# An edge MLP over gathered rows: TensorE's totals ahead of later tiles, biases four tiles ahead, first staging copies ahead of the weights

**Trace summary.** One profiled execution on the slowest core, in us unless ns is written; L12 is line 12 of the kernel. 1 busy time (PEld: TensorE's weight loads), 2 busy tenths in 40 slices (PEclk: granted clock), 3 DMA queues, 4 the chain that ended last, 5 costly groups with the idle time before them and its releaser, 6 DMA issues. The chain is left out here.

```text
span 5035.0 us, 106073 instructions
## 1 busy us (share of the span) xinstructions
PE 3667.9 (73%) x21821; PEld 2571.8 (51%) x21821; DVE 3142.1 (62%) x7890; ACT 2316.4 (46%) x6368; POOL 3097.5 (62%) x3284
## 2 busy tenths in 40 slices
PE   4666666666666666659997577878878787887885
PEld 1333333333333333334555466666666666666664
DVE  4677777777777777752112566666666666666665
ACT  4566666666666666641100244443434344344442
POOL 3377777777777777730000377777777676777771
PEclk9755555555555555559998799999999999999997
DMA  9521222122212221127672344444444444444442
GB/s 322 214 52 26 52 52 52 27 52 52 52 27 52 52 52 48 30 66 303 269 283 86 111 131 117 130 115 126 115 121 120 111 128 111 125 113 114 127 117 62
DMA packets 420668, 543.09 MB, mean 108 GB/s; under 512 B 91660, under 2 KB 353548, under 8 KB 407484
## 3 DMA queue, kind: packets, MB, share of 16 engines
q1 hardware_dynamic: 314988, 374.70, 22.1%
q0 software_dynamic: 105168, 162.77, 14.4%
HBM read 438.34 MB, written 98.81 MB: 107 GB/s over the span
## 5 line engine op out<-in xcount | busy, mean ns | idle before, releaser
L1497 POOL DMA_INDIRECT store<-p_table,store x1612 | 1523.0, 945 | 1210.8 <-ACT store L1420 739.8
L677 POOL DMA_INDIRECT store<-rel_table,store x1612 | 1522.3, 944 | 553.3 <-issue 490.8
L701 PE MATMUL ps<-store 128*65 128x128 f32 x3224 | 1052.3, 437 | 491.9 <-DMA store<-rel_table,store 339.1
L1550 PE MATMUL ps<-arena,ident 128*128 128x128 f32 x3224 | 708.2, 303 | 341.0 <-DVE arena L1654 292.3
L1432 ACT ACTIVATE store<-ps 128x128 f32<-128x128 f32 x1612 | 448.9, 278 | 1071.3 <-PE ps L1560 1005.0
L701 PEld LDWEIGHTS ps<-store 128*65 128x65 f32 x3224 | 496.6, 212 | 863.5 <-DVE arena L751 608.4
L1662 DVE TENSOR_TENSOR arena<-arena,ps 128x128 f32 x1612 | 461.5, 286 | 685.5 <-PE ps L1560 570.7
L641 ACT CAST arena<-ps 128x392 fp8e4<-128x392 f32 x784 | 799.9, 1020 | 0.0
L751 DVE TENSOR_TENSOR arena<-arena,ps 65x128 f32 x1612 | 451.8, 280 | 540.3 <-PE ps L701 415.4
L1550 PEld LDWEIGHTS ps<-arena,ident 128*128 128x128 f32 x3224 | 508.0, 198 | 508.3 <-ACT store L1432 274.1
L639 ACT ACTIVATE arena<-ps,less 128x392 bf16<-128x392 f32 x784 | 460.2, 587 | 635.0 <-PE ps L692 600.4
(11 more groups left out here) (210 smaller groups left out, 3266.3 us busy)
## 6 DMA issues: line engine op xcount, KB each, us to landing
arena<-counts SPq DMA_DIRECT2D x36, 3136.0 KB, 10.3
arena<-q_table SPq DMA_DIRECT2D x1612, 64.0 KB
rel_table<-arena SPq DMA_DIRECT2D x49, 1024.0 KB, 5.9
counts<-arena SPq DMA_DIRECT2D x12, 3136.0 KB
arena<-counts SPq DMA_DIRECT2D x24, 1536.0 KB
store<-rel_table,store POOLq DMA_INDIRECT x1612
store<-p_table,store POOLq DMA_INDIRECT x1612
arena<-in_xT SPq DMA_DIRECT2D x2, 1568.0 KB, 20.5
```

The costliest lines, as they stand in the source:

```text
L677: pool.indirect_dma_start(feat[:, u, 0:D], None, table, bass.IndirectOffsetOnAxis(ap=stage[:, u:u + 1], axis=0)).then_inc(landed[u], 16)
L701: nc.tensor.matmul(m.ps[0:D + 1, u % 3, 0:P], feat[:, u, :], onehot[:, u, :], start=True, stop=True).then_inc(summed, 1)
L1497: pool.indirect_dma_start(feat[:, u, :], None, p_table, bass.IndirectOffsetOnAxis(ap=stage[:, u:u + 1], axis=0)).then_inc(landed[u], 16)
L1550: nc.tensor.matmul(m.ps[:, 4 + (odd + u) % 2, 0:HID], m.ident[:], act_in[:, u % 3, :], start=True, stop=False)
```

**Starting point.**

- median of 3 runs: 5031.73 us (5027.65 to 5033.37)
- profiled execution: 5036.67 us, span 5035.0 us
- busy, whole span: PE 3667.9 us (73%), DVE 3142.1 (62%), GpSimd (POOL) 3097.5 (62%), ACT 2316.4 (46%)
- MLP stage, 3900 to 4900 us, busy of 1000 us: PE 808.57, DVE 651.82, POOL 707.89, ACT 407.99
- granted TensorE clock there: 0.95 of full speed

**Reference program.**

```python
def _L2_gnn_ref(x, edge_index, edge_attr, W1, b1, W2, b2, W_ih, b_ih, W_hh, b_hh):
    src, dst = edge_index
    m = jnp.concatenate([x[src], x[dst], edge_attr], axis=-1)      # 64 + 64 + 1
    m = jax.nn.relu(m @ W1.T + b1) @ W2.T + b2                     # 129 -> 128 -> 64
    aggr = jnp.zeros_like(x).at[dst].add(m)
    gi, gh = aggr @ W_ih.T + b_ih, x @ W_hh.T + b_hh
    ...                                                            # gates r, z and n
    return (1.0 - z) * n + z * x
```

**Patch.** In the steady loop TensorE issues `total` of tile u before `turn` of tile u + 3 and `hide` of tile u + 2, where it came after both. VectorE's `bias` runs four tiles ahead of `add` in place of three, with four buffers in place of three and a wait on the `hidden` of tile g - 4 in place of g - 3 (the count falls from g - 2 to g - 3); a phase of 0 to 3 takes the place of the odd flag, so that buffers rotate by four across iterations of 33 tiles. ScalarE makes the three staging copies of iteration 0 before it waits for the prepared weights.

```diff
-    act_in = take(3 * HID).rearrange("p (k d) -> p k d", k=3)
+    act_in = take(4 * HID).rearrange("p (k d) -> p k d", k=4)
...
-            iteration(2 * k + 1, 1, k, buffer)
-            iteration(2 * k + 2, 0, k, buffer)
+            iteration(2 * k + 1, 1 + 2 * buffer, k, buffer)
+            iteration(2 * k + 2, (2 + 2 * buffer) % 4, k, buffer)
...
+            for h in range(3):
+                restage(0, h)
             act.wait_ge(t.weights_made, 3)
             act.copy(sum_gates, m.ps[:, 6, 0:4 * D]).then_inc(t.weights_made, 1)
             act.copy(degree_gates, m.ps[:, 7, 0:4 * D]).then_inc(t.weights_made, 1)
-            for h in range(3):
-                restage(0, h)
...
-                nc.tensor.matmul(m.ps[:, 4 + (odd + u) % 2, 0:HID], m.ident[:], act_in[:, u % 3, :], start=True, stop=False)
+                nc.tensor.matmul(m.ps[:, 4 + (phase + u) % 2, 0:HID], m.ident[:], act_in[:, (phase + u) % 4, :], start=True, stop=False)
...
                 for u in range(n):
+                    total(i, phase, u)
                     if more or u + 3 < n:
-                        turn(i, odd, u + 3)
+                        turn(i, phase, u + 3)
                     if more or u + 2 < n:
-                        hide(i, odd, u + 2)
-                    total(i, odd, u)
+                        hide(i, phase, u + 2)
...
-                wait(dve, hidden, g - 2)
-                dve.scalar_tensor_tensor(act_in[:, u % 3, :], wc, m.attr[:, bass.ds(g, 1)],
+                wait(dve, hidden, g - 3)
+                dve.scalar_tensor_tensor(act_in[:, (phase + u) % 4, :], wc, m.attr[:, bass.ds(g, 1)],
                                          feat[:, u % RING0, :], op0=ALU.mult, op1=ALU.add).then_inc(biased, 1)
...
-                    if more or u + 3 < n:
-                        bias(i, odd, u + 3)
+                    if more or u + 4 < n:
+                        bias(i, phase, u + 4)
...
-            for u in range(3):
+            for u in range(4):
                 bias(0, 0, u)
```

More of the change, by code:

```diff
@@ L1368, in edge_mlp_and_tail @@
     few = THIRD
-    assert RING0 % few == 0
     words = PER * P // 4
@@ L1420, in restage, with turn @@
                 act.copy(stage[:, h * THIRD:h * THIRD + n], m.src[:, bass.ds(i * RING0 + h * THIRD, n)]).then_inc(staged, 1)
-            def turn(i, odd, u):
+            def turn(i, phase, u):
                 g = i * RING0 + u
@@ L1425, in turn, with relu @@
                 wait(act, hidden, g - 1)
-                act.copy(turned_hot[:, (odd + u) % 2, :], m.ps[:, 2, 0:P]).then_inc(turned, 1)
-            def relu(i, odd, u):
+                act.copy(turned_hot[:, (phase + u) % 2, :], m.ps[:, 2, 0:P]).then_inc(turned, 1)
+            def relu(i, phase, u):
                 g = i * RING0 + u
@@ L1431, in relu @@
                 wait(act, summed, g - 1, ET)
-                act.activation(act_out[:, (odd + u) % 2, :], m.ps[:, 4 + (odd + u) % 2, 0:HID], ACT.Relu).then_inc(activated, 1)
+                act.activation(act_out[:, (phase + u) % 2, :], m.ps[:, 4 + (phase + u) % 2, 0:HID], ACT.Relu).then_inc(activated, 1)
             def tail(k, u, buffer, n, all_added):
@@ L1460, in tail, with iteration @@
                     act.activation(parts[:, 2 * buffer:2 * buffer + n, D:2 * D], rest[:, 0:n, :], ACT.Copy, scale=LOW).then_inc(step, 1)
-            def iteration(i, odd, k, buffer):
+            def iteration(i, phase, k, buffer):
                 n, more = tiles_of(i), not (isinstance(i, int) and i == last)
@@ L1465, in iteration @@
                     if more or u + 3 < n:
-                        turn(i, odd, u + 3)
+                        turn(i, phase, u + 3)
                     if more or u + 2 < n:
-                        relu(i, odd, u + 2)
+                        relu(i, phase, u + 2)
                     if u == 1 and k is not None:
@@ L1472, in iteration @@
                         restage(i + 1, u // THIRD - 1)
-                    if k is not None and not odd:
+                    if k is not None and not phase % 2:
                         tail(k, u, buffer, 2, ET + RING0 * i + LATE)
+            for h in range(3):
+                restage(0, h)
             act.wait_ge(t.weights_made, 3)
@@ L1520, in iteration @@
                                  ).then_inc(fetched[u % THIRD], 16)
-                    if k is not None and u == 2 and not odd:
+                    if k is not None and u == 2 and not phase % 2:
                         if not isinstance(k, int) or k > 1:
@@ L1544, in turn, with hide @@
                 nc.tensor.transpose(m.ps[:, 2, 0:P], onehot[:, u % RING0, :], m.ident[:]).then_inc(spread, 1)
-            def hide(i, odd, u):
+            def hide(i, phase, u):
                 g = i * RING0 + u
@@ L1549, in hide, with total @@
                 pe.wait_ge(biased, g + 1)
-                nc.tensor.matmul(m.ps[:, 4 + (odd + u) % 2, 0:HID], m.ident[:], act_in[:, u % 3, :], start=True, stop=False)
+                nc.tensor.matmul(m.ps[:, 4 + (phase + u) % 2, 0:HID], m.ident[:], act_in[:, (phase + u) % 4, :], start=True, stop=False)
                 pe.wait_ge(turned, g + 1)
                 pe.wait_ge(fetched[u % THIRD], 16 * 3 * i + 16 * (u // THIRD) + 16)
-                nc.tensor.matmul(m.ps[:, 4 + (odd + u) % 2, 0:HID], turned_hot[:, (odd + u) % 2, :], window_q[:, u % THIRD, :],
+                nc.tensor.matmul(m.ps[:, 4 + (phase + u) % 2, 0:HID], turned_hot[:, (phase + u) % 2, :], window_q[:, u % THIRD, :],
                                  start=False, stop=True).then_inc(hidden, 1)
-            def total(i, odd, u):
+            def total(i, phase, u):
                 g = i * RING0 + u
@@ L1559, in total @@
                 pe.wait_ge(activated, g + 1)
-                nc.tensor.matmul(m.ps[:, bank_of[u % 3], 0:P], act_out[:, (odd + u) % 2, :], onehot[:, u, :], start=True,
+                nc.tensor.matmul(m.ps[:, bank_of[u % 3], 0:P], act_out[:, (phase + u) % 2, :], onehot[:, u, :], start=True,
                                  stop=True).then_inc(summed, 1)
@@ L1591, in partial_of, with iteration @@
                 p.then_inc(t.multiplied, 1)
-            def iteration(i, odd, k, buffer):
+            def iteration(i, phase, k, buffer):
                 n, more = tiles_of(i), not (isinstance(i, int) and i == last)
                 for u in range(n):
+                    total(i, phase, u)
                     if more or u + 3 < n:
-                        turn(i, odd, u + 3)
+                        turn(i, phase, u + 3)
                     if more or u + 2 < n:
-                        hide(i, odd, u + 2)
-                    total(i, odd, u)
+                        hide(i, phase, u + 2)
                     if k is not None:
-                        if u == 11 and not odd:
+                        if u == 11 and not phase % 2:
                             new_gates_of(k, 2)
                         if not (isinstance(k, int) and k == 0):
-                            for c in chunks_at(u if odd else RING0 + u):
+                            for c in chunks_at(u if phase % 2 else RING0 + u):
                                 partial_of(k, c, buffer)
@@ L1648, in compare, with bias, add @@
                                   ALU.is_equal).then_inc(compared, 1)
-            def bias(i, odd, u):
+            def bias(i, phase, u):
                 g = i * RING0 + u
                 dve.wait_ge(landed[u % RING0], 16 * (NB if u % RING0 < LAST0 else NB - 1) + 16 * i + 16 * (u // RING0) + 16)
-                wait(dve, hidden, g - 2)
-                dve.scalar_tensor_tensor(act_in[:, u % 3, :], wc, m.attr[:, bass.ds(g, 1)],
+                wait(dve, hidden, g - 3)
+                dve.scalar_tensor_tensor(act_in[:, (phase + u) % 4, :], wc, m.attr[:, bass.ds(g, 1)],
                                          feat[:, u % RING0, :], op0=ALU.mult, op1=ALU.add).then_inc(biased, 1)
-            def add(i, odd, u, base):
+            def add(i, phase, u, base):
                 g = i * RING0 + u
@@ L1732, in iteration @@
                 for u in range(n):
-                    if more or u + 3 < n:
-                        bias(i, odd, u + 3)
+                    if more or u + 4 < n:
+                        bias(i, phase, u + 4)
                     if u % THIRD == 0:
                         bases = load(dve, i * RING0 + u, min(THIRD, n - u))
-                    add(i, odd, u, bases[u % THIRD])
+                    add(i, phase, u, bases[u % THIRD])
                     if u % few == few - 1 and more:
@@ L1740, in iteration @@
                     if k is not None:
-                        if not odd:
+                        if not phase % 2:
                             tail(k, u, 2)
                         if not (isinstance(k, int) and k == 0):
-                            v = u if odd else RING0 + u
+                            v = u if phase % 2 else RING0 + u
```

**After the run.** The kernel now needs 2.5% less time.

| | before | changed |
|---|---|---|
| median | 5029.92 us (4 runs, 5027.65 to 5033.37) | 4905.30 us (4 runs, 4904.48 to 4908.48) |
| ratio | | 0.9753 (0.9736 to 0.977) |
| profiled execution | 5036.67 us, span 5035.0 us | 4904.48 us, span 4902.8 us |

The changed kernel is 124.6 us faster by medians and 132.2 us by the two profiled spans; the profiled execution of before was itself 6.8 us above its median. The four runs of before are the three of the table ahead and one more.

A forecast was written before the change was run, and what follows sets the result against it. It took the compute chain, held by TensorE's waits for VectorE's biases, to bound the MLP stage, with GpSimd next; -97.8, -14 and -17 make -129, or 4903, plus 7 given back: 4910 us, range 4893 to 4950.

The forecast's parts named there:

- What bounded the stage before: MLP stage: compute chain sets the pace at 1.31 us a tile, gathers on GpSimd close behind at 1.249.
- echo of late totals: GpSimd's gathers in the MLP: 97.8 us of waits for staging copies, which themselves wait for totals.
- The main cause of the gain: TensorE in the MLP: most of 268.8 us of waits for VectorE's biases should go, some 0.18 us a tile.
- this term: GpSimd's gathers in the MLP: waits for staging copies vanish, -97.8 us.
- The cap: MLP stage: GpSimd becomes the bound at 1.249 us a gather, so only part of the 268.8 us is earned.
- the pace of compute: Compute chain in the MLP: falls from 1.31 by 0.18 to 1.13 us a tile, under 1.249.
- The head start: Start of the MLP stage: first gather no longer waits for the weights, about 1.5 us after 2812.72, -14 us.
- The drain: End of the MLP stage: last add 8 us after the last gather in place of 25, -17 us.
- bursts that fill the ring: GRU iterations: bursts that still fill the ring, 7 us given back.
- The sum without them: Whole kernel: savings of 129 us together, giving 4903 us before 7 us are given back.
- The way to end slower: MLP: each total waits for its ReLU, 0.25 us a tile, chain 1.38, time 5145 us; chance of slower 0.04.

**Why the prediction was right.**

The prediction said 4910 us, range 4893 to 4950; the changed kernel took 4905.3.

**What bounded the stage before.** It said the compute chain did, at 1.31 us a tile, with GpSimd close behind at 1.249 us a gather, and that GpSimd's waits for staging copies were only the echo of late totals. Right for the steady stage: with 5 of every 11 gathers left out, and the biases of those tiles reading the rows of the tile before, the kernel before still took 1.315 us a tile and 5018.25 us, against 5034.59. Only at the stage's start did gathers set the pace (56 biases up to 2900 us, 1.245 us each).

**The main cause of the gain.** TensorE hardly stands still any more for biases that sit on VectorE behind a comparison of 11 tiles (1.62 us) and a chunk's add (0.68 us): with 5 of 11 gathers left out of both kernels, these waits fell from 0.179 to 0.021 us a tile. Compute's own pace fell from 1.315 to 1.049 us a tile, both measured in these two kernels; that is under the 1.249 us of a gather, so the gathers run without a break: from first to last 2012.2 us in place of 2110.0, which is 97.8 of the 132.2 us between the profiled spans. The prediction named this term with that number.

**The cap.** It said that GpSimd would become the bound and only part of the compute's gain be earned. Right, and more so than it thought: of the 0.266 us a tile that compute gained, 0.066 (1.315 less 1.249) could be earned. With 5 of 11 gathers left out the changed kernel takes 4593.33 us. The size of that step was off: the pace of compute was put at 1.13 us a tile, by taking off nothing but the waits for biases, 0.18. Those fell by 0.16. Another 0.11 came off the time in which TensorE's matmuls are recorded busy, and the prediction had no term for it. It was measured at a granted clock of 0.99 of full speed against 0.96 before; how much of it is the clock was not separated. The error cost nothing, because anything under 1.249 gives the same time.

**Each of two parts is enough.** The prediction put the gain on both together. With the old order of totals and biases four ahead the kernel took 4904.75 us; with totals first and biases three ahead 4905.44. In both the gathers span 2012 to 2013 us, so either brings compute under 1.249, and the second then buys nothing that can be measured. Both had the early staging copies, which alone were worth 21.8 us. How much each gives to compute's own pace was not measured.

**The head start.** It expected 14 us from staging copies that no longer wait for the weights: the profile shows 15.0, and with them back behind the weights the kernel took 4920.90 us, 15.6 more. Its reason, that the bound engine starts earlier, holds for the changed kernel. But the same edit alone was worth 21.8 us in the kernel before (5014.01 against 5035.84), where compute is the steady bound: there the first 70 us of the stage ran at the gathers' pace, with 13.3 of 17.6 us of waits for landings. The runs of that kernel spread over 14.7 us. Its profiled execution was 15.1 us shorter than that of before, but its lead shrank to 4.5 us in the middle of the stage and grew again, so why it gains 21.8 us stays open.

**The drain.** It expected the last add 8 us behind the last gather in place of 25, so -17: measured 7.8. The 25 was read from an add that two more follow; to the last one it is 26.1, so the term is -18.3. The 8 had no row behind it, so that it came out is in part luck. The 7 us given back for bursts that fill the ring weren't needed: 1.2 us of waits for staging are left. The sum without them, 4903, lies 2 us from the result; its terms came from a profiled execution 6.8 us slower than its median, and measured in that way they are worth 132.2 us, where the medians differ by 124.6. That it lies so near is luck in part.

**The way to end slower.** It feared that each total, right behind the next hide, would wait for its ReLU. The list of waits in 1900 us of the changed kernel has no total that waits for ScalarE; it has totals' weight loads and matmuls waiting 111.3 and 85.2 us for an earlier add on VectorE. These waits cost nothing behind GpSimd's pace: without them, in the old order of totals, the time was the same (4904.75).

**Which engine looks busy.** The Trainium skill's page "Perfetto Trace Analysis", section "Identifying the Most-Contended Engine", names the engine with the highest occupancy as the one to work on, with a warning that this is a poor measure for TensorE. For TensorE it goes by the share of peak arithmetic and by the busy share of the weight loads. With the weight loads for TensorE, that rule names GpSimd in both kernels. After the change GpSimd is busy 756 of 1000 us (3800 to 4800), the weight loads 736 and TensorE's matmuls 842, and GpSimd is the bound. Before it GpSimd was busy 708 of 1000 us (3900 to 4900) and the weight loads 684, but GpSimd was not the bound: with 5 of 11 of its gathers left out only 16.3 us were gained. Busy time doesn't show how full GpSimd is either: each gather shows 944 ns busy and 0.30 us of "issue" behind it, and the two together, 1.249 us, are its full cost. The same page's section 'What "DMA-bound" means' lists the case where the issuing engine's sequencer is solid with DMA instructions; the trace agrees if that 0.30 us is counted with them.

**What to carry to other kernels.**

Where two engines' chains have nearly the same pace, find the floor of the second before pricing the first: the same instruction in another stage, unblocked, gave it here to the tenth of a microsecond (2012.2 us), and it capped a gain of 0.266 us a tile at 0.066. In front of a long instruction on an in-order engine, look at how much work its consumer has left: with one total and one turn, 2.3 us of VectorE's work cost TensorE 1.93 us, with two hides, three totals and three turns 0.52. One step of lead, by order or by a buffer, was enough here, and a second didn't change the time. A head start for a pipeline's first stage can pay also when a later stage bounds the steady state, if that stage starts by waiting for data: here it was worth 21.8 us, not all of it explained.

**What the runs showed of the hardware.**

Indirect gathers of 128 rows on GpSimd held a cadence of 1.249 us (0.944 busy, 0.30 to the next) in both layers that use them. From 2900 to 4800 us of the changed kernel no "issue" gap was longer than 0.3 us, and no gather of the stage took more than 1.055. In the changed kernel they start under VectorE's long fills, and the timeline shows no stretch:
```profile
2813.29 5.39 DVE L1756 MEMSET arena<- 128x6400 f32 x1 [1.32 <-issue]
2813.36 0.94 POOL L1496 DMA_INDIRECT store<-p_table,store  x1 [0.30 <-issue]
2814.60 0.94 POOL L1496 DMA_INDIRECT store<-p_table,store  x1 [0.30 <-issue]
...
2815.85 0.95 POOL L1496 DMA_INDIRECT store<-p_table,store  x1 [0.30 <-issue]
2817.10 0.94 POOL L1496 DMA_INDIRECT store<-p_table,store  x1 [0.30 <-issue]
2818.34 0.94 POOL L1496 DMA_INDIRECT store<-p_table,store  x1 [0.30 <-issue]
2818.60 4.62 DVE L1644 TENSOR_TENSOR arena<-ps,local 128x1408 f32<-128x1408 f32 x3
```
The Trainium skill's page "SBUF — State Buffer", section "SBUF: two separate sides", warns that GpSimd cannot write descriptors while VectorE runs an operation in a two-port mode. No run here shows such a block: the gathers keep their 1.25 us beside this fill and this comparison. Whether either operation runs in that mode the trace does not tell, so these rows are no test of the warning.

A second thing that wasn't expected: the kernel bound by compute varied more from run to run (5027.65 to 5039.01 over all runs of before) than those bound by gathers (4904.48 to 4908.48 for the changed kernel, 4903.96 to 4908.77 for the two with the order or the depth undone). Why was not tried.
